# Second attention of a small vision tower: the order of the softmax on VectorE, and of projections and joins on TensorE

### What does this kernel compute?

```python
outs = []
for e in range(4):
    q = (x @ wq[e].T).reshape(b, s, 12, 16).transpose(0, 2, 1, 3)
    k = (x @ wk[e].T).reshape(b, s, 12, 16).transpose(0, 2, 1, 3)
    v = (x @ wv[e].T).reshape(b, s, 12, 16).transpose(0, 2, 1, 3)
    scores = jnp.einsum('bhqd,bhkd->bhqk', q, k) * scale
    scores = jnp.where(mask, scores, NEG)
    attn = jax.nn.softmax(scores, axis=-1)
    o = jnp.einsum('bhqk,bhkd->bhqd', attn, v).transpose(0, 2, 1, 3).reshape(b, s, h)
    outs.append(o @ wo[e].T)
fused = jnp.concatenate(outs, axis=-1)
return jax.nn.silu(fused @ w_gate.T) * (fused @ w_up.T)
```

### What does the change do?

On VectorE, `softmax1_in(n)` is cut into two: the masks (which keep the name) and `softmax1_shift(n)` (maximum and subtraction). The order per step was masks, maximum, subtraction of step n+2, then sum, reciprocal, product of step n+1. It is now masks of n+1, then sum, reciprocal, product of n, then maximum and subtraction of n+1. On TensorE and ScalarE the projections, values and joins are put into other steps. The second score product of the start now stands ahead of the second half of the first values. No instruction is added or taken away.

```diff
 # ScalarE
             for n in range(N1):
                 e, t = divmod(n, NT)
+                both = e == 0 and t == 1 or e == 1 and t == 2
                 pT1_out(n)
-                if e < EA - 1:
-                    if t == 0 and e >= 1:
-                        qk_out(e + 1, 0)
-                    elif t == 1:
-                        qk_out(e + 1, 2)
-                    elif t == 3:
-                        v_out(e + 1, 0)
+                if t == 0 and e < EA - 1:
+                    qk_out(e + 1, 2)
+                elif both:
+                    v_out(e + 1, 0)
+                elif e == 0:
+                    qk_out(2, t - 2)
+                elif e == 1 and t == 3:
+                    qk_out(3, 0)
+                elif e == EA - 2 and t >= 2:
+                    v_out(e + 1, t - 2)
+                if e >= 1 and t == (1 if e < EA - 1 else 0):
+                    fT_out(e - 1)
                 if n + 2 < N1:
                     exp1(n + 2)
+                if both:
+                    v_out(e + 1, 1)
+                elif e == 1 and t == 3:
+                    qk_out(3, 1)
                 if 4 <= n < 4 + PAIRS:
                     fade_out(n - 4)
-                if e < EA - 1:
-                    if t == 0 and e >= 1:
-                        qk_out(e + 1, 1)
-                    elif t == 3:
-                        v_out(e + 1, 1)
-                if e >= 1 and t == (2 if e < EA - 1 else 0):
-                    fT_out(e - 1)
                 oT_out(n)
 # VectorE
             softmax1_in(0)
-            softmax1_in(1)
-            softmax1_out(0)
+            softmax1_shift(0)
             N1 = EA * NT
-            for n in range(N1 - 1):
-                if n + 2 < N1:
-                    softmax1_in(n + 2)
-                softmax1_out(n + 1)
+            for n in range(N1):
+                if n + 1 < N1:
+                    softmax1_in(n + 1)
+                softmax1_out(n)
+                if n + 1 < N1:
+                    softmax1_shift(n + 1)
 # TensorE
             scores1(0)
             values_in(0, 0)
+            scores1(1)
             values_in(0, 1)
-            scores1(1)
             project1(1, 1)
             project1(1, 0)
...
                 turn1(n)
-                if e < EA - 1:
-                    if t == 0 and e >= 1:
-                        project1(e + 1, 0)
-                        project1(e + 1, 1)
-                    elif t == 1:
-                        project1(e + 1, 2)
-                    elif t == 2 and e >= 1:
-                        join(e - 1, 0)
-                        join(e - 1, 1)
-                    elif t == 3:
-                        values_in(e + 1, 0)
-                        values_in(e + 1, 1)
-                elif t == 0:
+                if t == 0 and e < EA - 1:
+                    project1(e + 1, 2)
+                elif e == 0 and t == 1 or e == 1 and t == 2:
+                    values_in(e + 1, 0)
+                    values_in(e + 1, 1)
+                elif e == 0:
+                    project1(2, t - 2)
+                elif t == (1 if e < EA - 1 else 0):
                     join(e - 1, 0)
                     join(e - 1, 1)
+                elif e == 1:
+                    project1(3, 0)
+                    project1(3, 1)
+                elif e == EA - 2:
+                    values_in(e + 1, t - 2)
                 elif t < 3:
```

More of the change, by code:

```diff
@@ L1156, in softmax1_in @@
             def softmax1_in(n):
-                k, x = n % 3, n % 2
+                k = n % 3
                 dve.wait_ge(s["s1_mm"], n + 1)
@@ L1160, in softmax1_in @@
                     dve.wait_ge(s["t1_mm"], n - 2)
-                pk = p1[:, k].rearrange("p a m j -> p (a m) j")
                 mask = causal[:, :].unsqueeze(1).unsqueeze(1).to_broadcast([P, 2, 2, S])
@@ L1168, in softmax1_in, with softmax1_shift @@
                 ins.then_inc(s["s1_read"], 1)
+            def softmax1_shift(n):
+                pk = p1[:, n % 3].rearrange("p a m j -> p (a m) j")
+                x = n % 2
                 dve.wait_ge(s["s1_read"], n + 1)
```

### What does the profiler show before the change?

One profiled execution on the slowest core, in us unless ns is written; L12 is line 12 of the kernel. 1 busy time (PEld: TensorE's weight loads), 2 busy tenths in 40 slices (PEclk: granted clock), 3 DMA queues, 4 the chain that ended last, 5 costly groups with the idle time before them and its releaser, 6 DMA issues.

```text
span 409.6 us, 8771 instructions
## 1 busy us (share of the span) xinstructions
PE 384.5 (94%) x3602; PEld 315.0 (77%) x3602; DVE 250.9 (61%) x728; ACT 174.7 (43%) x304; POOL 45.6 (11%) x97
## 2 busy tenths in 40 slices
PE   8999999999877899999999989999999999999993
PEld 8988878788554657565548788998999899879783
DVE  1567766603497988888444487558458206677344
ACT  1256551842455565755435635235224310551420
POOL 7130010330000000100001400000000200304003
PEclk9999999999978999999999999999999989989999
DMA  7999500000289100000003996224401000000001
GB/s 194 258 223 252 118 9 2 2 0 0 61 229 272 53 2 2 2 2 3 2 0 87 280 265 162 77 60 134 130 9 56 2 0 2 2 2 2 0 2 38
DMA packets 28725, 30.69 MB, mean 75 GB/s; under 512 B 4867, under 2 KB 24137, under 8 KB 28686
## 3 DMA queue, kind: packets, MB, share of 16 engines
q1 hardware_dynamic: 28220, 29.96, 29.1%
q10 hardware_dynamic: 306, 0.17, 0.2%
q0 software_dynamic: 160, 0.01, 0.0%
HBM read 29.73 MB, written 0.39 MB: 74 GB/s over the span
## 4 chain that ended last, share of the span: by engine, by line
PE 73%; DVE 15%; ACT 5%; issue 2%; DMA 2%; POOL 2%; SPq 0%; DVEq 0%; POOLq 0%
PE ps L1510 66%; PE ps L1514 6%; DMA front<-in_x 2%; DVE front L1170 2%; DVE front L1171 2%; PE ps L1522 2%; DVE front L1179 1%; DVE front L1181 1%; DVE front L1164 1%; DVE bn L1015 1%; POOL rstd L524 1%; ACT front L745 1%; DVE front L1166 1%; DVE xn L1030 1%; DVE mv L1018 0%
## 5 line engine op out<-in xcount | busy, mean ns | idle before, releaser
L1510 PE MATMUL ps<-halves 128*128 128x512 f32 (+2 forms) x380 | 84.1, 376 | 1.3 <-ACT front L732 1.3
L1510 PEld LDWEIGHTS ps<-halves 128*128 128x128 f32 x380 | 66.5, 188 | 13.4 <-ACT front L732 1.7
L1510 PE MATMUL ps<-wide,front 128*128 128x192 f32 x432 | 73.7, 332 | 0.0
L1510 PEld LDWEIGHTS ps<-wide,front 128*128 128x128 f32 x432 | 72.0, 194 | 1.0 <-issue 0.5
L1510 PEld LDWEIGHTS ps<-front 64*32 64x32 f32 (+3 forms) x1488 | 52.0, 134 | 21.8 <-issue 9.4
L1510 PE MATMUL ps<-front 64*32 64x64 f32 (+3 forms) x1488 | 60.7, 245 | 8.1 <-ACT front L745 3.0
L732 ACT ACTIVATE front<-ps,colc 128x512 f32<-128x512 f32 x60 | 39.6, 690 | 52.3 <-PE ps L1510 52.2
L1313 DVE SCALAR_TENSOR_TENSOR xn<-ps,small,xn 128x192 f32<-128x192 f32 x28 | 9.7, 410 | 29.7 <-PE ps L1510 29.7
L1514 PE MATMUL ps<-ident,front 128*128 128x128 f32 x144 | 21.5, 286 | 6.5 <-DVE front L1181 5.3
L1514 PEld LDWEIGHTS ps<-ident,front 128*128 128x128 f32 x144 | 16.2, 144 | 10.2 <-DVE front L1181 7.2
L1510 PE MATMUL ps<-xT,turned 128*64 128x256 f32 (+1 forms) x96 | 23.4, 482 | 0.0
(11 more groups left out here) (280 smaller groups left out, 555.5 us busy)
## 6 DMA issues: line engine op xcount, KB each, us to landing
wide<-in_w SPq DMA_DIRECT2D x8, 576.0 KB, 4.7
wide<-in_w SPq DMA_DIRECT2D x8, 384.0 KB, 5.8
wide<-in_w SPq DMA_DIRECT2D x16, 192.0 KB, 6.3
front<-in_a2w SPq DMA_DIRECT2D x5, 576.0 KB
front<-in_a1w SPq DMA_DIRECT2D x5, 384.0 KB
front<-in_x SPq DMA_DIRECT2D x3, 512.0 KB, 7.9
front<-in_w_qkv SPq DMA_DIRECT2D x2, 576.0 KB, 7.7
front<-in_a1w SPq DMA_DIRECT2D x5, 192.0 KB
```

Source lines behind the costliest of these rows:

```text
L1510: return pe.matmul(o, l, r, start=start, stop=stop)
```

### How fast was the old version?

| what | value |
|---|---|
| time, median of 3 | 411.89 us (410.68 to 412.82) |
| time of the profiled execution | 411.31 us |
| its span on the core | 409.6 us |
| TensorE (PE) busy | 384.5 us, 94% |
| VectorE (DVE) busy | 250.9 us, 61% |
| ScalarE (ACT) busy | 174.7 us, 43% |
| chain that ended last | PE 73%, DVE 15%, ACT 5% |

### Did it help?

The edit saved 0.97% of the run time.

The kernel with the change takes 407.69 us (median of 19 executions, 404.66 to 410.71), the kernel before 411.89 us on the same chips (median of 19, 409.3 to 414.09). The medians are 4.2 us apart. The ratio of the means is 0.9903, with a 95% interval of 0.9875 to 0.9931.

A forecast was written before the change was run, and what follows sets the result against it. The prediction took VectorE and TensorE holding each other up in the second attention as the bound. Its terms, 5.5 - 0.9 + 1, gave about 5.5 us gained, so 406.4 us, range 403.8 to 409.4.

The forecast's parts named there:

- VectorE and TensorE hold each other up, and about 5.5 of VectorE's 8.0 us of waits for scores go: Second attention, 16 steps: some 5.5 us of VectorE's 8.0 us of waits go, 2 to 3 us stay in heavy steps.
- The order makes the room, and the spreading keeps steps level: Second attention: about 7 us of VectorE work, not 5.1, between product and masks; most TensorE steps near or under 5.1 us.
- A late exponential as the price, 0.9 us once: ScalarE's 0.84 us exponential has only the next masks to hide behind; shows once, about 0.9 us, before the last sum.
- the strongest way to the other side: Late exponentials on ScalarE hold back transposed products' copies; sum waits about 0.6 us in 16 steps: 414 us; slower, chance 0.06.
- The last transposes lose TensorE's backlog, 1 us: End of second attention: last transposes, started at 199.39 us behind TensorE's own backlog, lose it, gaining about 1 us.
- Nothing later on the chain absorbs it: After the second attention: nothing seen later on the chain absorbs the gain of about 5.5 us.

### Why was the prediction right or wrong?

The main cause of the 4.2 us is in the second attention: from its first masks to the experts' first tokens the kernel needs 101.95 us instead of 106.73 us (full clock in both, the second measured on the kernel before with only later loads changed), 4.8 us less. It takes both parts. Putting projections, joins and the second score product elsewhere (the spreading) gives 1.9 us of it. VectorE's order on top of that gives 2.9 us. Alone the order gives less: the four steps from the eighth on took 23.10 us where they took 22.41 us, and the kernel took 409.65 us beside 411.48 us, 1.8 us less.

In the medians of the whole kernel the order's share doesn't show: the spreading alone took 407.77 us, the whole change 407.69 us. It shows when executions are sorted by their mean granted clock. The nine of the whole change at 0.984 or more took 404.66 to 407.11 us, 405.98 us on average; the ten of the spreading alone, all at 0.987 or more, took 406.13 to 409.64 us, 407.87 us on average, 1.9 us more. The sorting was done after the fact and supports the traces; it is no proof by itself.

- **The time.** 406.4 us was forecast with a range of 403.8 to 409.4, and 407.69 us measured. The direction and the place were right. That the forecast lies so near is in part luck, as the terms below show.
- **VectorE and TensorE hold each other up, and about 5.5 of VectorE's 8.0 us of waits for scores go.** The mechanism was right, the term far too large. In the two traces the waits fell by 3.6 us (8.0 to 4.4 us), but 1.7 us of the 8.0 were a drop of TensorE's clock in the trace before. At full clock they were 6.3 us, and so 1.9 us went. Two waits of 1.6 us stayed, 3.3 us where 2 to 3 were expected: one behind the two projections in one step and one behind the third join. The two joins before it caused none.
- **The order makes the room, and the spreading keeps steps level.** In the four steps from the eighth on TensorE was busy for 21.06 of 22.41 us, VectorE for about 20.1 us. The spreading only reorders TensorE's work within these steps and leaves them at 22.41 us; with the order on top they take 21.79 us. So TensorE is nearly the limit there, and little can be won. The spreading wins elsewhere: it takes work out of the last steps (from the masks of step 12 to those of 15 TensorE was busy for 16.92 of 17.27 us, and then for 13.34 of 16.37 us) and puts two projections (3.6 us) into the first expert's steps, where TensorE had been busy for only 15.02 of 19.42 us.
- **A late exponential as the price, 0.9 us once.** That once is exact: the last sum waited 0.91 us. But the strongest way to the other side, exponentials that hold back ScalarE's copies, also happened in part. TensorE waited 2.2 and 1.9 us for the copies of values and outputs, and with the order alone 4.2 us for the copies of transposed products. The third join started after 1.86 us of such a wait, and the masks behind it waited 1.65 us, so VectorE paid in the end. The Trainium skill ("PSUM — Partial Sum Buffer", section "Engine vs sequencer instructions") says that ScalarE's queue is strictly first in, first out; the traces agree, as the output copy starts 0.75 us after the start of the 0.84 us exponential ahead of it.
- **The last transposes lose TensorE's backlog, 1 us.** It was 2.0 us: 199.39 us was 2.06 us after the last product (its 0.96 us from 196.37 us), and is now 0.04 us after it. With the 0.91 us of the late exponential, the piece from the last masks to the experts' first tokens became 1.1 us shorter (26.11 to 25.05 us), where the forecast had 0.1 us.
- **Left out: a step of VectorE got shorter**, 4.97 us instead of 5.10 us, about 2.0 us over 15 steps. The maximum used to follow the masks that it reads and began 0.44 us after the last mask's start; now the sum of another tile follows them, 0.33 us after it. The Trainium skill ("VectorE: DVE Perf Modes", section "The DRAIN you can't avoid") measured that a semaphore between copies costs nothing; here an operation that waits for the one in front of it starts 0.11 us later than one that doesn't, and the measurement decides.
- **Nothing later on the chain absorbs it.** This step failed. Expert 3's first weights are loaded behind 5.8 MB of class weights (five times 1152 KB), and their copy on ScalarE started at 246.32 us where before it was 249.41 us, 3.1 us sooner, though the attention had ended 5.5 us sooner. With these loads alone moved ahead, the copy started at 236.87 us, TensorE's waits for ScalarE in that stretch fell from 3.4 to 1.3 us, and the experts' stretch from 127.90 to 125.44 us. So about 2.5 us of the gain were given back there, in this pair of traces. In the kernel's time it is less: 407.44 us with the loads moved, within the noise of 407.69 us, and at like clocks 405.33 against 405.98 us (at 0.984 or more) and 409.22 against 409.48 us (at 0.983 or less) on average. What the late load costs in most executions is open.
- **The clock.** It was left out of the sum. The whole change's 19 executions split by mean granted clock: nine at 0.984 or more took 404.66 to 407.11 us, ten at 0.975 to 0.983 took 407.69 to 410.71 us. This split is not new: of 29 executions of the kernel before, thirteen at 0.984 or more took 409.71 to 411.81 us and sixteen at 0.983 or less took 411.08 to 414.91 us. So the clock doesn't make the gain, which is 4.5 us between the upper groups and 3.2 us between the lower ones, on average. But the spreading alone had no execution under 0.987 in ten. With the weights' load moved, the trace of the whole change had a drop on the third join, and the three steps from the twelfth took 19.94 us instead of 16.65 us: 3.3 us, more than the order's 2.9 us. With the class weights' loads spread, the trace had a drop on the same join. That the new order together with the spreading invites this drop is only argued, from the TensorE idle of about 2 us right before the join; the whole change's own trace has the same idle and no drop.

The forecast sum of 5.5 us in the attention is near the 4.8 us at full clock by terms that were wrong in both directions: 1.9 us of waits instead of 5.5, 1.1 us at the end instead of 0.1, and 2.0 us of shorter steps that it didn't have. What was given back in the experts is a cause that it did not have either.

### What carries over to other kernels?

First sum each engine's work over the steps of one period. Where TensorE is busy for nearly all of it (here 21 of 22.4 us per four steps), a better order of VectorE's own work can win little, and moving TensorE's work within these steps wins nothing; what pays is moving TensorE's work to steps where it has room. When operations of one engine are reordered, look at what stands behind their results in the next engine's program: a later exponential delays every copy behind it. And when a stage gets shorter, look at the first load that a later stage waits for, and at what is queued ahead of it.

### What did the runs show of the hardware?

- TensorE's granted clock fell to 0.50 (1.2 of 2.4 GHz) for some 3 to 7 us in the middle of loaded stretches. The place changed from trace to trace, but two traces of the whole change with moved loads had it on the same join. In the attention each drop began within 1.2 us of TensorE's start after an idle of 0.84 to 1.87 us; an idle of 1.86 us in another trace went by without a drop.
- What a drop costs depends on who is ahead, and on how long it lasts: one in the spreading alone, from 176 to 179.5 us, left the way from the first masks to the experts' tokens at 105.06 us, 0.24 us over the 104.82 us at full clock, where TensorE had room (at full clock it waited 1.39 us for VectorE right behind that place); one from 180 to 187 us, on the whole change's third join, cost 3.3 us.
- SyncE began to issue the class weights' loads 5.5 us sooner (214.77 against 220.32 us), but its sixteen issues took 18.2 us instead of 16.0 us, so the next load, expert 3's first weights, was issued 3.3 us sooner (232.98 against 236.27 us) and used 3.1 us sooner (246.32 against 249.41 us).
